# Loads in turns, own tokens in halves, and a new order of steps in an attention plus soft-MoE kernel on 8 cores

### What does this kernel compute?

```python
def attn(x, w_qkv, w_proj):            # B=8, N=512, C=128, H=16 heads of D=8
    q, k, v = heads(x @ w_qkv.T)
    q, k = rms_norm(q), rms_norm(k)
    a = softmax(einsum('bhnd,bhmd->bhnm', q, k) * D ** -0.5)
    y = einsum('bhnm,bhmd->bhnd', a, v)
    Vn = v / maximum(norm(v), 1e-12)
    y = y - sum(y * Vn, axis=-1) * Vn
    return merge(y) @ w_proj.T

def ffn(x, phi, W, b):                 # 64 experts of 32 slots: 2048 slots
    logits = einsum('bmd,dnp->bmnp', x, phi)
    dispatch = softmax(logits, axis=0)             # over the 8 batch entries
    combine = softmax(logits over all n, p)        # over the 2048 slots
    slots = einsum('bmd,bmnp->bnpd', x, dispatch)
    y = einsum('bnpd,nde->bnpe', slots, W) + b
    return einsum('bnpd,bmnp->bmd', y, combine)

xn = layernorm(x)
return x + attn(xn, w_qkv, w_proj) + ffn(xn, phi, W, b)
```

### What was edited?

The list of steps is another one. Own tokens are loaded in two halves, each with its own semaphore, and VectorE waits for each half by itself. The load of w_qkv moves from ScalarE's queue to SyncE's, behind the own tokens. The 4 phi chunks and the 7 other entries are issued by turns (phi0, entry 1, phi1, entry 2, ...) instead of all of phi first. ScalarE copies the high part of the own transposed tokens in two halves; the q, k, v products of tokens 0 to 255 wait for the first half alone. In the new list xT1 follows L2 (before: qkv3), phi2 and phi3 stand behind qkv3, the stacks behind L6, and some A, pv and y steps stand together that were apart.

```diff
--- before.py
+++ after.py
@@ -70,16 +70,16 @@
 
 
 PLAN_TEXT = """
-    warm0 stats0 norm0 wq phi0 xT0 phi1 warm1 phi2 qkv0 L0 stats1 stats2 norm1 qkv1 norm2 qkv2 stats3 phi3 L1
-    qkv3 rmsA xT1 L2 xT2 rmsB rmsC split0 L3 L4 split1 values D0 D1 norm3 D2 stackT0 stats4 stats5 stackT1 L5
-    stackT2 stackT3 L6 xT3 warm2 norm4 A0 norm5 A1 L7 D3 stats6 A2 A3 pv0 xT4 D4 A4 stats7 A5 pv1 D5 A6 A7 pv2
-    norm6 D6 xT5 A8 norm7 A9 pv3 yT0 D7 D8 max1 xT6 A10 A11 max2 pv4 D9 D10 xT7 pv5 A12 A13 D11 D12 max3 pv6 A14
-    A15 max4 D13 D14 D15 A16 max5 A17 max6 own pv7 D16 D17 yT1 D18 D19 squares Y0 A18 max7 A19 pv8 Y1 disp0 D20
-    D21 D22 D23 maxT disp1 D24 D25 maxB low0 pv9 A20 A21 D26 D27 low1 D28 D29 sub0 disp2 slots0 A22 A23 low2 D30
-    D31 D32 D33 A24 A25 pv10 pv11 y0 disp3 D34 low3 D35 comb0 D36 D37 D38 D39 D40 D41 disp4 A26 A27 slots1 D42
-    yT2 sub1 D43 D44 pv12 A28 A29 low4 Y2 D45 D46 pv13 A30 sub2 A31 pv14 y1 pv15 disp5 D47 sub3 D48 D49 yT3 D50
-    comb1 low5 D51 Y3 D52 fin D53 slots2 D54 D55 comb2 tail y2 C0 C1 disp6 C2 low6 AOT disp7 C3 low7 slots3 C4
-    y3 C5 proj comb3 C6 out C7
+    stats0 norm0 wq xT0 phi0 stats1 phi1 warm0 warm1 qkv0 stats2 norm1 qkv1 L0 norm2 qkv2 L1 qkv3 rmsA phi2 phi3
+    L2 stats3 xT1 L3 xT2 rmsB L4 norm3 L5 rmsC split0 values L6 D0 D1 xT3 split1 stats4 D2 stackT0 stats5
+    stackT1 L7 stackT2 D3 stackT3 D4 norm4 A0 warm2 A1 norm5 A2 A3 xT4 D5 A4 pv0 stats6 pv1 A5 A6 xT5 norm6 A7
+    A8 pv2 D6 pv3 A9 stats7 A10 max1 xT6 squares D7 yT0 A11 norm7 D8 D9 D10 xT7 A12 max2 A13 pv4 D11 D12 D13
+    max3 D14 max4 A14 A15 max5 pv5 pv6 D15 pv7 A16 A17 Y0 yT1 D16 D17 disp0 D18 D19 max6 Y1 max7 D20 D21 D22
+    disp1 D23 maxT D24 low0 D25 own D26 maxB A18 low1 A19 pv8 D27 D28 D29 disp2 D30 A20 A21 slots0 D31 D32 disp3
+    D33 low2 D34 D35 pv9 y0 A22 A23 D36 D37 D38 sub0 D39 A24 A25 pv10 pv11 yT2 low3 D40 D41 disp4 sub1 D42 A26
+    A27 slots1 D43 D44 D45 D46 A28 A29 pv12 y1 pv13 A30 sub2 A31 disp5 Y2 D47 pv14 low4 pv15 yT3 D48 low5 comb0
+    D49 D50 D51 D52 D53 disp6 D54 Y3 D55 tail comb1 disp7 slots2 C0 low6 y2 C1 low7 comb2 sub3 slots3 C2 fin y3
+    C3 C4 AOT C5 proj out comb3 C6 C7
 """
 
 
@@ -185,7 +185,8 @@
         pvb = ctx.enter_context(nc.psum_tensor("pvb", [P, 512], F32))
 
 
-        x_in, wq_in, wp_in, bias_in = sem("x_in"), sem("wq_in"), sem("wp_in"), sem("bias_in")
+        x_in = [sem("x_in0"), sem("x_in1")]
+        wq_in, wp_in, bias_in = sem("wq_in"), sem("wp_in"), sem("bias_in")
         phi_in = [sem(f"phi_in{c}") for c in range(CH)]
         rest_in = [sem(f"rest_in{j}") for j in range(OTHERS)]
         W_in = [sem(f"W_in{c}") for c in range(CH)]
@@ -193,7 +194,7 @@
 
         ring_filled, bank_filled, pv_done, comb_done = sem("ring_filled"), sem("bank_filled"), sem("pv_done"), sem("comb_done")
 
-        ring_read, xTh_out, phih_out, yT_out = sem("ring_read"), sem("xTh_out"), sem("phih_out"), sem("yT_out")
+        ring_read, half_out, xTh_out, phih_out, yT_out = sem("ring_read"), sem("half_out"), sem("xTh_out"), sem("phih_out"), sem("yT_out")
         bank_read_act = sem("bank_read_act")
         ln_out, disp_high, disp_full, weights_out = sem("ln_out"), sem("disp_high"), sem("disp_full"), sem("weights_out")
         xnh_out, xnl_out, disp_low = sem("xnh_out"), sem("xnl_out"), sem("disp_low")
@@ -231,11 +232,14 @@
 
         @block.sync
         def _(sp):
-            sp.dma_start(x[:], x_own.rearrange("(p t) c -> p t c", t=TT)).then_inc(x_in, 16)
-            for c in range(CH):
-                sp.dma_start(phi_raw[:, c * CW:(c + 1) * CW], phi[:, c * CW:(c + 1) * CW]).then_inc(phi_in[c], 16)
-            for j in range(OTHERS):
-                sp.dma_start(x_stage[:, j], x_rest[j].rearrange("(p t) c -> p t c", t=TT)).then_inc(rest_in[j], 16)
+            for pair in range(2):
+                ts = slice(2 * pair, 2 * pair + 2)
+                sp.dma_start(x[:, ts], x_own.rearrange("(p t) c -> p t c", t=TT)[:, ts]).then_inc(x_in[pair], 16)
+            sp.dma_start(wq_raw, wq_t).then_inc(wq_in, 16)
+            for k in range(OTHERS):
+                if k < CH:
+                    sp.dma_start(phi_raw[:, k * CW:(k + 1) * CW], phi[:, k * CW:(k + 1) * CW]).then_inc(phi_in[k], 16)
+                sp.dma_start(x_stage[:, k], x_rest[k].rearrange("(p t) c -> p t c", t=TT)).then_inc(rest_in[k], 16)
             sp.dma_start(wp[:], wp_t).then_inc(wp_in, 16)
 
             for q in range(P // NP):
@@ -298,7 +302,7 @@
                 t = step[1]
                 dst = bank_slot(step)
                 qkv_out, m = dst[:, 0:3 * C], slice(t * P, (t + 1) * P)
-                pe.wait_ge(xTh_out, 1)
+                pe.wait_ge(half_out if t < TT // 2 else xTh_out, 1)
                 pe.wait_ge(wq_out, 1)
                 nc.tensor.matmul(qkv_out, xT_h[:, 0, m], wq_h[:], start=True, stop=False)
                 pe.wait_ge(wq_out, 2)
@@ -503,7 +507,11 @@
             def tokens_high(step):
                 k = BANKS[step]
                 act.wait_ge(bank_filled, k + 1)
-                copy(xT_h[:, step[1], :], bank_at(k)[:]).then_inc(xTh_out, 1)
+                if step[1] == 0:
+                    copy(xT_h[:, 0, 0:NT // 2], bank_at(k)[:, 0:NT // 2]).then_inc(half_out, 1)
+                    copy(xT_h[:, 0, NT // 2:NT], bank_at(k)[:, NT // 2:NT]).then_inc(xTh_out, 1)
+                else:
+                    copy(xT_h[:, step[1], :], bank_at(k)[:]).then_inc(xTh_out, 1)
 
             def bank_full(step):
                 k = BANKS[step]
@@ -581,7 +589,6 @@
                 nc.scalar.activation(part, part, ACT.Exp).then_inc(weights_out, 1)
 
             nc.scalar.preload_act_table_set("natural_log_exp_and_others")
-            act.dma_start(wq_raw, wq_t).then_inc(wq_in, 16)
             for step in SCALAR_PLAN:
                 name, n = step
                 if name == "phi":
@@ -621,11 +628,13 @@
                 return bank_at(k)[:]
 
             def token_stats(n):
-                dve.wait_ge(rest_in[n - 1] if n else x_in, 16)
+                if n > 0:
+                    dve.wait_ge(rest_in[n - 1], 16)
                 src = x_stage[:, n - 1] if n else x
                 if n == 0:
                     for pair in range(2):
                         ts = slice(2 * pair, 2 * pair + 2)
+                        dve.wait_ge(x_in[pair], 16)
                         for t in range(2 * pair, 2 * pair + 2):
                             nc.vector.bn_stats(stats[:, 0, t, :], x[:, t, :]).then_inc(stats_out, 1)
                         for t in range(2 * pair, 2 * pair + 2):
```

### Where does the old version spend its time?

One profiled execution on the slowest core, in us unless ns is written; L12 is line 12 of the kernel. 1 busy time (PEld: TensorE's weight loads), 2 busy tenths in 40 slices (PEclk: granted clock), 3 DMA queues, 4 the chain that ended last, 5 costly groups with the idle time before them and its releaser, 6 DMA issues.

```text
span 170.8 us, 2895 instructions; the slowest of 8 cores (168.9 to 170.8 us)
## 1 busy us (share of the span) xinstructions
PE 162.7 (95%) x1046; PEld 121.3 (71%) x1046; DVE 148.6 (87%) x259; ACT 133.2 (78%) x146; POOL 15.5 (9%) x24
## 2 busy tenths in 40 slices
PE   6994899999999999999999999999999999999993
PEld 6973787755466655868768757778564888899893
DVE  0848999999999899999999999999899999997224
ACT  3178489999999899999988979989999694795000
POOL 4334140223500000000000000000000000000000
DMA  5999920000006700000000003300001500000002
GB/s 144 227 252 204 162 61 0 0 0 4 2 0 205 286 4 2 0 0 0 4 0 0 0 4 115 130 0 2 4 0 27 219 4 0 2 4 0 0 4 61
DMA packets 5294, 9.10 MB, mean 53 GB/s; under 512 B 416, under 2 KB 3232, under 8 KB 4768
## 3 DMA queue, kind: packets, MB, share of 16 engines
q1 hardware_dynamic: 5136, 8.72, 18.7%
q10 hardware_dynamic: 144, 0.20, 0.3%
HBM read 8.65 MB, written 0.26 MB: 52 GB/s over the span
## 4 chain that ended last, share of the span: by engine, by line
PE 82%; DMA 6%; ACT 4%; DVE 4%; SPq 1%; issue 1%
PE ring L259 16%; PE ring L261 15%; PE ring L260 15%; PE pvb L367 9%; DMA W_sb<-x_rest 6%; PE ring L445 5%; PE ring L353 3%; PE pvb L445 2%; PE bank L386 2%; ACT stackT L491 2%; PE bank L388 2%; PE bank L387 2%; PE bank L399 2%; PE bank L294 1%; PE ring L316 1%; PE bank L377 1%
## 5 line engine op out<-in xcount | busy, mean ns | idle before, releaser
L557 ACT ACTIVATE E<-ring 128x1024 f32<-128x1024 f32 x56 | 56.5, 1030 | 9.6 <-PE ring L261 9.0
L731 DVE SCALAR_TENSOR_TENSOR acc<-E,acc 128x1024 f32<-128x1024 f32 x48 | 58.2, 1220 | 2.4 <-ACT E L557 0.4
L259 PE MATMUL ring<-phi_h,xT_h 128*128 128x512 f32 x112 | 45.5, 406 | 0.0
L261 PE MATMUL ring<-phi_h,xT_l 128*128 128x512 f32 x112 | 43.8, 391 | 0.0
L260 PE MATMUL ring<-phi_l,xT_h 128*128 128x512 f32 x112 | 43.7, 390 | 0.0
L550 ACT ACTIVATE probs<-ring 128x1024 f32<-128x1024 f32 x32 | 31.1, 1032 | 2.0 <-PE ring L353 1.7
L259 PEld LDWEIGHTS ring<-phi_h,xT_h 128*128 128x128 f32 x112 | 21.0, 188 | 10.5 <-ACT E L557 4.8
L261 PEld LDWEIGHTS ring<-phi_h,xT_l 128*128 128x128 f32 x112 | 21.0, 188 | 4.6
L260 PEld LDWEIGHTS ring<-phi_l,xT_h 128*128 128x128 f32 x112 | 21.1, 188 | 3.9
L367 PE MATMUL pvb<-probs,V 128*32 128x512 f32 x128 | 16.8, 604 | 0.2 <-ACT probs L550 0.2
L445 PE MATMUL ring<-y,LT 128*128 128x129 f32 x96 | 13.2, 275 | 0.0
(11 more groups left out here) (130 smaller groups left out, 218.5 us busy)
## 6 DMA issues: line engine op xcount, KB each, us to landing
W_sb<-W SPq DMA_DIRECT2D x4, 1024.0 KB, 5.9
W_sb<-x_rest SPq DMA_DIRECT2D x7, 256.0 KB, 10.9
acc<-phi SPq DMA_DIRECT2D x4, 256.0 KB, 6.2
y<-b SPq DMA_DIRECT2D x4, 256.0 KB, 9.5
x<-x_own SPq DMA_DIRECT2D x1, 256.0 KB, 3.8
out<-x SPq DMA_DIRECT2D x4, 64.0 KB, 1.6
work<-wq_t ACTq DMA_DIRECT2D x1, 192.0 KB, 3.9
wp<-wp_t SPq DMA_DIRECT2D x1, 64.0 KB, 11.0
```

The costliest lines, as they stand in the source:

```text
L259: nc.tensor.matmul(dst, st_h, mv_h, start=True, stop=False)
L261: return nc.tensor.matmul(dst, st_l, mv_h, start=False, stop=True)
L557: nc.scalar.activation(E[:, d % E_RING, :], src, ACT.Exp).then_inc(ring_read, 1)
L731: nc.vector.scalar_tensor_tensor(out=dst, in0=E[:, d % E_RING, :], scalar=MOST, in1=dst, op0=ALU.min, op1=ALU.add).then_inc(sum_out, 1)
```

### What were the times without the change?

| | before |
|---|---|
| time, median of 3 runs | 171.92 us (171.32 to 195.76) |
| profiled execution: own time, span of its slowest core | 172.57 us, 170.8 us |
| spans of the 8 cores | 168.9 to 170.8 us |
| granted TensorE clock | 0.999 to 1.000 on every core |
| busy: TensorE / VectorE / ScalarE / GpSimd | 162.7 / 148.6 / 133.2 / 15.5 us |
| chain that ended last, by engine | PE 82%, DMA 6%, ACT 4%, DVE 4% |
| loads, issue to landing | own tokens 256 KB 3.8 us; w_qkv 192 KB 3.9; phi 4 x 256 KB, median 6.2; others 7 x 256 KB, median 10.9 |
| first instructions that read own tokens / the first other entry | 4.53 us / 13.35 us |

### What did the forecast say?

TensorE was taken to bound the kernel almost from the first difference to the end. Terms of 2.9, 0.3, 0.2 and 0.3 us sum to 3.7 of 171.9 us, predicting 168.2 us, range 166.3 to 170.6.

### What happened to the run time?

Faster: a run takes 0.99% less time than it did.

| | before | after |
|---|---|---|
| time, median of 3 (before) and of 12 executions (after) | 171.92 us (171.32 to 195.76) | 170.56 us (170.17 to 190.84) |
| ratio of times, 95% interval | | 0.9901 [0.9873, 0.9929] |
| profiled execution: own time, slowest core's span | 172.57 us, 170.8 us | 170.17 us, 168.4 us |
| median span of the 8 cores | 169.2 us | 168.1 us |
| first read of the first other entry, median core (slowest) | 11.6 us (13.35) | 10.6 us (11.0) |

The change makes the kernel 1.0% faster, about 1.7 us; 168.2 us had been forecast.

What follows compares the result with a forecast made beforehand.

Steps and rivals of the forecast that it cites:

- That only the start could move much: Whole kernel: only what precedes TensorE's stream from the first difference, and that stream's length, can move the time.
- nearly all TensorE's from xT1 on: From xT1 at 17.85 us the chain of waits was said to run nearly all on TensorE.
- 2.85 us are lost in TensorE's hole: Start, 15 to 20 us: TensorE, out of own work, is busy 2.15 of 5 us; closing both engines' holes gives 2.9 us.
- The entry lands at about 9 us, and xT1 runs at 13 to 14: Start: with 960 KB loaded instead of 1,728, the first other entry lands at about 9 us, not 13.33; 4.5 us lead to xT1.
- The sum: Loads ahead of and with the first other entry: 1,728 KB before, 960 KB now, giving its landing at the old pace.
- Half loads, half copies and earlier products give 0.3 us: Start: own tokens loaded and copied in halves, with earlier q, k, v products, should give 0.3 us.
- Two changes of tiling less, 0.2 us, and 0.3 us from the stacks: TensorE's stream: fewer tiling changes at about 0.09 us each, 0.2 us; stack transposes behind own logits may save ScalarE waits, 0.3 us.
- The counts (50 and 48): TensorE's matmuls: about 50 changes of tiling counted before and 48 after.
- The strongest way to slower: Middle: VectorE has almost no slack, so the new list could make TensorE wait for ring slots, 174 us; slower has chance 0.05.

### Why was the prediction wrong?

The main cause of the 1.0%: TensorE no longer waits for the first other entry at the start. Before, it stood idle right ahead of xT1, the transposes of that entry's difference, for 0.3 to 2.0 us on seven cores and for 3.1 us on the slowest; in the changed kernel it does so on none. At equal work the median core reaches the differences 1.5 us earlier: xT1 stands at 15.8 us and not 16.1, as the loads by turns bring the entry earlier, and the new list has one own-logits step of 1.37 us more ahead of it. Neither does it alone. With the old list and all the new loads the kernel took 1.0081 of the time before, with the new list and the old loads 1.0196, with both 0.9901; in the two single runs VectorE was held up beside GpSimd (see below). With all of phi loaded first again, in the changed kernel, the cores at full clock took about 171.1 us where the changed kernel takes 168.1.

- **That only the start could move much: right.** From the first difference on, TensorE's stream takes a time that the list alone fixes: 148.0 us with the old list, 145.6 with the new one (which has 2.7 us of own logits less in it), within 0.4 us on all cores at full clock and with every arrangement of loads. The chain was not nearly all TensorE's from xT1 on, though: from 27.2 to 33.7 us it ran through ScalarE, in the kernel before.
- **"2.85 us are lost in TensorE's hole": mis-sized, the main failure.** 2.9 us of the forecast 3.7 rested on it. The hole did close, but it was priced on the core that the page shows, the slowest of eight, where the first other entry was first read at 13.35 us. On the seven others it was read at 11.4 to 11.9 us, TensorE's idle time from 15 to 20 us was 0.35 to 1.35 us, and its whole wait 0.3 to 2.0 us. Closing 2.85 us on one core only brings that core (170.8 us) back into line with the others (169.4 at most). What then sets the time is the median core, and it gained 1.1 us in all.
- **"The entry lands at about 9 us, and xT1 runs at 13 to 14": too early.** The entry landed at 10.0 us (median core; 11.6 before) and was read at 10.6, and xT1 ran at 15.8. Three things were missing. The pace of the loads isn't even: on core 4 the first read of phi0, behind 448 KB of own tokens and w_qkv, came at 9.25 us, and phi0, moved back in the queue, had been read at 7.7 us before. VectorE reads the entry only after phi0's low part. And its list has phi1's low part between the statistics of the first two entries, so that 5.1 us and not 4.5 lead from the entry's first read to xT1. The sum counted who moves ahead in the queue and not who moves back.
- **"Half loads, half copies and earlier products give 0.3 us": nothing seen.** The own tokens' transpose came a microsecond earlier, but with own tokens loaded whole and w_qkv on ScalarE's queue again the kernel took 0.9904 of the time before, as the changed one does (0.9901): the high part of phi0, which the own logits need, is begun at 9.2 us either way. The half copies and the earlier products stayed in that run, so what they are worth alone is not shown.
- **"Two changes of tiling less, 0.2 us, and 0.3 us from the stacks": the sign was wrong for the stream as a whole.** The counts (50 and 48) were right, but that a change of tiling costs the 0.09 us is not shown: the same slow first step of 0.32 us stands behind four transposes on the whole array, where the tiling stays. From the first difference on the new list is 0.35 us longer at equal work. Between 25 and 60 us TensorE was busy 34.0 us of 35 in the changed kernel's slowest core and 34.7 in that of before, and both began the differences at 22.8 to 22.9 us; ScalarE, which makes the exponentials, was busy 5.00 of 5 us in both stretches from 30 to 40 in either kernel, so why the new list waits more there stays open.
- **What it didn't see: GpSimd against VectorE.** With the new list and all of phi first, scaling and subtracting the second other entry took VectorE 3.8 us and not 1.83, since GpSimd made two low parts of phi in the same microseconds. With GpSimd held back until then, nothing else changed, it took 1.84 us and the cores 169.75 us. The turns keep the changed kernel out of this: there the scaling is over 0.4 to 0.9 us before GpSimd begins. With the old list and the new loads the two engines meet as well: on six cores a VectorE operation on four numbers a row took 0.82 to 0.98 us and not 0.17, and ended with GpSimd's low part of phi2. The Trainium skill, "SBUF — State Buffer", section "Who interferes with whom", says that VectorE's operations with two inputs in SBUF and its two-port modes contend with GpSimd for a shared pair of ports, and that of the two whoever issues second is blocked entirely. The traces agree: the scaling and the subtraction together took 2.0 us more, while the reduction that runs beside GpSimd in the changed kernel kept its 1.21 us.
- **The strongest way to slower, TensorE waiting for ring slots in the middle, did not come about**: it is busy 20.00 us of 20 from 60 to 80 us; the few tenths above, between 30 and 60 us, are all there is of it.

So a gain was rightly forecast, at more than twice its size: 3.7 us for 1.7.

### What carries over to other kernels?

Before a hole on the profile's page is priced, look for it on the other cores: the page shows the slowest one, and a wait that it alone has is worth only its distance to the next. When loads are put in another order, list for each load that moves back which engine's in-order list it now holds up, and change the list and the loads together: here each alone was slower than the kernel before. A load that stands on the chain isn't worth its wait, if another path stands right behind it: the first chunk of phi landed some 5 us earlier on four cores, with its load issued from ScalarE's queue, and they took as long as without that, while own tokens came 3.7 us late on the other four (1.0104 of the time before). And when one engine's work moves in time, check what GpSimd and VectorE do side by side there: with the new list and the old loads, 0.5 us in GpSimd's start stood between a core of 168.6 us and one of 170.5.

### What did the runs show of the hardware?

A wait of TensorE near the start can cost more than itself. With the old list and the new loads, core 0's TensorE waited 2.0 us for the own tokens' high part, and then matmuls of 512 columns came 0.43 us apart and not 0.23. Busy time by stretch of that core, with the granted clock third from last:

```profile
5.00:10.00 5.00, 3.65 (x33) 3.46 (x32) 2.42 (x9) 0.30 (x1) 1.10 (x2) 1.00 0.76 227
10.00:15.00 5.00, 3.89 (x10) 3.02 (x11) 4.60 (x17) 2.51 (x6) 1.91 (x2) 0.66 1.04 267
15.00:20.00 5.00, 5.00 (x30) 4.42 (x29) 4.90 (x24) 4.80 (x8) 1.42 (x2) 1.00 1.17 225
```

A mean of 0.66 is a stretch at the lower of the two levels, 1.2 GHz, between ones at 2.4; TensorE had been busy 3.65 of the 5 us before it. With the first phi chunk issued from ScalarE's queue (1.0104 of the time before) three cores show the same behind waits of 1.8 to 2.2 us, with a mean clock of 0.99 over the execution and 171.9 to 172.0 us, where the fourth late core, at full clock, has 170.7, though it waited 2.4 us. The Trainium skill, "TensorE: Matmul & The Clock Gate", Part 1, says that an idle TensorE falls back to 1.2 GHz. The traces agree in that each of these falls stands behind such a wait, but the wait of 2.4 us had none behind it. In the eleven executions of the changed kernel behind its ratio no core is under 0.998; of twelve of the kernel before, timed later, three had cores at 0.99, and these spanned up to 172.2 us.

That the first large load of a start lands so late is open: 256 KB of phi, issued at 2.1 us, landed at 8.5 to 9.7 us, and behind them phi1 was read 1.3 us later. Issued at 0.7 us from ScalarE's queue, they landed at 4.0 to 4.7 us on four cores and at 7.9 to 8.3 on four. Which of the loads or of the other cores' traffic holds them was not tried.
